# A spectral filter's second transposition through DRAM: rows ordered so that a chunk of frequencies is one store and one load

## The edit

The second transposition's buffer in DRAM gets the shape (8 slots, 112 rows, 4 frequencies, 96 channels). Its rows are the 56 rows of the image in both parts, without the gaps, and ordered by pair of rows, then part, then parity; the columns of the matrix `ma` are reordered for that, so that `inv1` gives 112 columns for a frequency instead of 128, and `down` and `colout` 112 partitions. A chunk's four frequencies are one store, and one load that fills 16 partitions of `rowin`, every eighth one from n on. The fifth frequency of the first chunk has a slot, a small store and a small load of its own. All the loads are issued by SyncE. The rows of the matrix `fi` are reordered to match `rowin`.

```diff
...
 HALVES = [[f for f in chunk if f < KH] for chunk in SPECTRA]
 KEPT = [len(chunk) for chunk in HALVES]
 FIRST = [sum(KEPT[:n]) for n in range(NC2)]
+QUARTER, SLOTS, RP = 4, NC2 + 1, 2 * W
 
 
 FF = 384
...
         colin = [sb(f"colin{i}", [128, NB2, HF]) for i in range(R)]
 
         spec = hid
-        images = [sb(f"images{i}", [C, max(KEPT), 2, 128]) for i in range(R)]
-        colout = [sb(f"colout{i}", [128, max(KEPT), C]) for i in range(R)]
+        images = [sb(f"images{i}", [C, max(KEPT), 2, RP]) for i in range(R)]
+        colout = [sb(f"colout{i}", [RP, max(KEPT), C]) for i in range(R)]
         mirrored = [sb(f"mirrored{i}", [128, 2, HF]) for i in range(R)]
 
         gaps_clear, impulse = sem("gaps_clear"), sem("impulse")
...
                     eng.dma_start(colin[n % R][part * RI:part * RI + W, a:a + split, :], src).then_inc(
                         turn_first if n == 0 and a == 0 else colin_loaded[n % R], 16)
 
-        def load_rows(eng, n, part):
+        def stored(n):
+            return 16 * (n // R + 1) + (16 if n % R == 0 else 0)
+
+        def store_rows(eng, n):
+            eng.dma_start(s.turn_dram[1][n, :, :, :], colout[n % R][:, 0:QUARTER, :]).then_inc(colout_stored[n % R], 16)
+            if n == 0:
+                eng.dma_start(extra_rows([(C, RP), (1, C)]), colout[0][:, QUARTER, :]).then_inc(colout_stored[0], 16)
+
+        def extra_rows(dims):
             dram = s.turn_dram[1]
-            for parity in range(2):
-                src = bass.AP(dram.tensor, dram.offset + ((part * RI + parity) * KHP + FIRST[n]) * C,
-                              [(C, KEPT[n]), (2 * KHP * C, W // 2), (1, C)])
-                at = part * RI + parity * KHP + FIRST[n]
-                eng.dma_start(s.rowin[at:at + KEPT[n], :, :], src).then_inc(s.rows_moved, 16)
+            return bass.AP(dram.tensor, dram.offset + NC2 * RP * QUARTER * C, dims)
+
+        def load_rows(eng, n):
+            dram = s.turn_dram[1]
+            src = bass.AP(dram.tensor, dram.offset + n * RP * QUARTER * C, [(C, 4 * QUARTER), (4 * QUARTER * C, W // 2), (1, C)])
+            eng.dma_start(s.rowin[n:128:SLOTS, :, :], src).then_inc(s.rows_moved, 16)
+            if n == 0:
+                eng.dma_start(s.rowin[NC2:128:QUARTER * SLOTS, :, :], extra_rows([(C, 4), (4 * C, W // 2), (1, C)])).then_inc(
+                    s.rows_moved, 16)
 
         with nc.Block(no_gpsimd_drain=True) as block:
             @block.gpsimd
...
                     load_columns(sp, n)
                 sp.wait_ge(gaps_clear, R + 1)
                 for n in range(NC2):
-                    sp.wait_ge(colout_stored[n % R], 16 * (n // R + 1))
-                    load_rows(sp, n, 0)
-                    if n + 1 < NC2:
-                        load_rows(sp, n, 1)
+                    sp.wait_ge(colout_stored[n % R], stored(n))
+                    load_rows(sp, n)
 
             @block.tensor
             def _(pe):
...
                         for e in range(min(2, KEPT[n] - i)):
                             f = FIRST[n] + i + e
                             for half in range(2):
-                                at = (2 * e + half) * 128
-                                last = nc.tensor.matmul(ps(key)[0:C, at:at + 128],
+                                at = (2 * e + half) * RP
+                                last = nc.tensor.matmul(ps(key)[0:C, at:at + RP],
                                                         spec[n % R][:, i + e, half * C:(half + 1) * C],
-                                                        k["ma"][:, f * 128:(f + 1) * 128], start=True, stop=True)
+                                                        k["ma"][:, f * RP:(f + 1) * RP], start=True, stop=True)
                         last.then_inc(filled(key), 1)
 
                 def down(n):
...
                     take(pe, ("down", n))
                     for i in range(KEPT[n]):
                         for half in range(2):
-                            last = nc.tensor.matmul(ps(("down", n))[:, i * C:(i + 1) * C], images[n % R][:, i, half, :],
+                            last = nc.tensor.matmul(ps(("down", n))[0:RP, i * C:(i + 1) * C], images[n % R][:, i, half, :],
                                                     k["w2f"][0:C, half * C:(half + 1) * C], start=(half == 0),
                                                     stop=(half == 1))
                     last.then_inc(filled(("down", n)), 1)
...
                         if n >= R and i == 0:
                             full(act, ("down", n - R))
                         nc.scalar.activation(images[n % R][:, i:i + count, :, :].rearrange("p f h x -> p (f h x)"),
-                                             ps(key)[0:C, 0:count * 256], ACT.Copy).then_inc(emptied(key), 1)
+                                             ps(key)[0:C, 0:count * 2 * RP], ACT.Copy).then_inc(emptied(key), 1)
 
                 def lowered(n):
                     full(act, ("down", n))
                     if n >= R:
-                        act.wait_ge(colout_stored[n % R], 16 * (n // R))
+                        act.wait_ge(colout_stored[n % R], stored(n - R))
                     nc.scalar.activation(colout[n % R][:, 0:KEPT[n], :].rearrange("p f c -> p (f c)"),
-                                         ps(("down", n))[:, 0:KEPT[n] * C], ACT.Copy).then_inc(emptied(("down", n)), 1)
+                                         ps(("down", n))[0:RP, 0:KEPT[n] * C], ACT.Copy).then_inc(emptied(("down", n)), 1)
                     moved(act, ("down", n))
-                    act.dma_start(s.turn_dram[1][:, FIRST[n]:FIRST[n] + KEPT[n], :],
-                                  colout[n % R][:, 0:KEPT[n], :]).then_inc(colout_stored[n % R], 16)
+                    store_rows(act, n)
 
                 for n in range(NC2):
                     imaged(n)
                     if n:
                         lowered(n - 1)
                 lowered(NC2 - 1)
-                act.wait_ge(gaps_clear, R + 1)
-                act.wait_ge(colout_stored[(NC2 - 1) % R], 16 * ((NC2 - 1) // R + 1))
-                load_rows(act, NC2 - 1, 1)
-
             @block.vector
             def _(dve):
                 link = chain(dve, s.dve_step)
...
                     take(pe, ("inv2", n))
                     if n == 0:
                         stay_warm(nc, s, ps(("inv2", n)), ROWS_WAIT)
-                        pe.wait_ge(s.rows_moved, 64 * NC2)
+                        pe.wait_ge(s.rows_moved, 16 * SLOTS)
                     for e in range(NB2 // 2):
                         last = nc.tensor.matmul(ps(("inv2", n))[0:C, 2 * e * W:2 * (e + 1) * W], s.rowin[:, n * NB2 // 2 + e, :],
                                                 k["fi"][:, :], start=True, stop=True)
...
     "group_sum": (C, C), "alpha": (128, 1), "beta": (128, 1), "ones": (128, 1), "eps": (128, 1),
     "center": (C, C),
     "w1f": (KP, HF), "diag": (128, HF), "impulse": (128, HF), "f1": (128, 128), "fi": (128, 2 * W),
-    "m2": (128, W * 128), "ma": (128, KH * 128), "sign": (128, 1), "w2f": (KP, 2 * C), "shift2": (C, 1),
+    "m2": (128, W * 128), "ma": (128, KH * RP), "sign": (128, 1), "w2f": (KP, 2 * C), "shift2": (C, 1),
     "wk3": (C + 1, C), "wv3": (C + 1, C), "wff3": (C, C), "wq3t": (C, C + 1), "bff3": (C + 1, C),
     "own_head": (C, C),
     "fb1_2": (128, NFT), "fb2_2": (C, 1), "fb1_3": (128, NFT), "fb2_3": (C, 1),
...
         s.dve_step = sem("dve_step")
         s.squares_ready, s.sums_ready, s.std_ready = sem("squares_ready"), sem("sums_ready"), sem("std_ready")
         s.val_dram, s.feat_dram = [nc.dram_tensor(n, [C, T], F32).ap() for n in ("val_dram", "feat_dram")]
-        s.turn_dram = [nc.dram_tensor(f"turn{i}", [128, n, h], F32).ap() for i, (n, h) in enumerate(((W, HF), (KHP, C)))]
+        s.turn_dram = [nc.dram_tensor(f"turn{i}", list(shape), F32).ap()
+                       for i, shape in enumerate(((128, W, HF), (SLOTS, RP, QUARTER, C)))]
         s.quantised = {n: (sb(f"w1q_{n}", [C, FF], F8), sb(f"w2q_{n}", [128, NFT * C], F8)) for n in (2, 3)}
         s.images_cleared, s.twists_loaded = sem("images_cleared"), sem("twists_loaded")
         s.common = [*s.bank_full, *s.bank_read, *s.x_loaded, s.x_stored, s.x_copied, s.gn_moments, s.gn_var,
...
     order, halves = sum(SPECTRA, []), sum(HALVES, [])
     out["f1"] = parts(whole[:, order], -1).astype(np.float32)
     back = parts(whole, 1)[:, 0:W]
-    out["fi"] = np.zeros((2, 2, KHP, 2, W), np.float32)
+    out["fi"] = np.zeros((2, 2, QUARTER, SLOTS, 2, W), np.float32)
     for part in range(2):
         for parity in range(2):
-            out["fi"][part, parity, 0:KH, parity] = back[part * RI:part * RI + W][halves]
+            rows = back[part * RI:part * RI + W][halves]
+            for slot in range(SLOTS):
+                kept = rows[FIRST[slot]:FIRST[slot] + QUARTER] if slot < NC2 else rows[QUARTER:KEPT[0]]
+                out["fi"][part, parity, 0:len(kept), slot, parity] = kept
```

(3 more changed lines are left out.)

## The program it belongs to

```python
def _L2_attn_ref(x, w1, bn1_gamma, ..., r, i, rb, ib, w2, bn2_gamma, ...):
    h = jnp.einsum('bnc,hc->bnh', x, w1)                 # 96 -> 192
    h = jax.nn.relu(_bn(h, bn1_gamma, bn1_beta, bn1_mean, bn1_var))
    X = jnp.fft.fft(h, axis=1, norm='ortho')             # over the 3136 tokens
    rd = jnp.diagonal(r)
    idg = jnp.diagonal(i)
    xr = jax.nn.relu(X.real * rd - X.imag * idg + rb)
    xi = jax.nn.relu(X.imag * rd + X.real * idg + ib)
    y = jnp.fft.ifft(xr + 1j * xi, axis=1, norm='ortho').real.astype(jnp.float32)
    o = jnp.einsum('bnh,ch->bnc', y, w2)                 # 192 -> 96
    return _bn(o, bn2_gamma, bn2_beta, bn2_mean, bn2_var)
...
t = t + _L2_attn_ref(_ln_t(t), ...)
t = t + _L2_ffn_ref(_ln_t(t), ...)
t = t + _L3_attn_ref(_ln_t(t), ...)
t = t + _L3_ffn_ref(_ln_t(t), ...)
```

## Where the time went without the edit

| | before |
|---|---|
| three runs, us | 565.82, 525.4, 520.01 |
| median, us | 525.4 |
| the profiled execution's own time, us | 522.22 |
| its span on the slowest core, us | 520.4 |
| spans of the 8 cores, us | 511.0 to 520.4 |
| mean granted TensorE clock, by core | 0.936 to 0.956 |
| PE, DVE, ACT, POOL busy, share of the span | 89%, 56%, 31%, 11% |
| mean DMA rate over the span | 94 GB/s |

### Its profile

How to read it: one execution, slowest core, us unless ns; L and a number is a source line. 1 busy time by engine, 2 the same in 40 slices (tenths; PEclk the granted TensorE clock), 3 DMA queues, 4 the chain that set the end, 5 groups by cost and what they waited for, 6 DMA issues and landing times. The chain is left out here.

```text
span 520.4 us, 7447 instructions; the slowest of 8 cores (511.0 to 520.4 us)
## 1 busy us (share of the span) xinstructions
PE 460.6 (89%) x2821; PEld 356.0 (68%) x2821; DVE 289.6 (56%) x600; ACT 159.1 (31%) x323; POOL 55.9 (11%) x42
## 2 busy tenths in 40 slices
PE   2899989999999967699998998899899976989983
PEld 1598768768797844345967766776699954858551
DVE  4799799855681553353344219443133301997697
ACT  4410312301201121143421106134022210697395
POOL 7200421000000000006400000400000000120021
PEclk9699998999999989889679899799989996999997
DMA  8800000804074446047950520043856531000002
GB/s 249 280 2 1 0 0 1 217 25 117 1 184 121 114 124 172 1 138 205 337 174 1 129 57 1 2 181 122 229 129 136 105 84 18 2 1 3 0 14 81
DMA packets 33275, 48.92 MB, mean 94 GB/s; under 512 B 5384, under 2 KB 29016, under 8 KB 32408
## 3 DMA queue, kind: packets, MB, share of 16 engines
q1 hardware_dynamic: 32000, 46.93, 32.3%
q10 hardware_dynamic: 1240, 1.51, 0.9%
HBM read 30.26 MB, written 18.17 MB: 93 GB/s over the span
## 5 line engine op out<-in xcount | busy, mean ns | idle before, releaser
L512 PE MATMUL psum<-stream_high,wconv_high 128*98 128x392 f32 (+1 forms) x248 | 81.1, 327 | 0.0
L512 PE MATMUL psum<-stream_low,wconv_high 128*98 128x392 f32 (+1 forms) x248 | 80.0, 323 | 0.0
L512 PE MATMUL psum<-stream_high,wconv_low 128*98 128x392 f32 (+1 forms) x248 | 80.0, 323 | 0.0
L160 PE MATMUL psum<-small_consts 128*128 128x320 f32 x170 | 57.0, 484 | 18.1 <-DMA small_consts<-small_in 9.7
L160 PEld LDWEIGHTS psum<-small_consts 128*128 128x128 f32 x170 | 33.9, 209 | 33.5 <-issue 14.7
L553 PE MATMUL psum<-band,vt 112*32 112x336 f32 (+6 forms) x312 | 40.4, 644 | 6.5 <-DMA band<-image 6.5
L512 PEld LDWEIGHTS psum<-stream_high,wconv_high 128*98 128x98 f32 x248 | 41.6, 168 | 6.0 <-issue 2.2
L512 PEld LDWEIGHTS psum<-stream_low,wconv_high 128*98 128x98 f32 x248 | 41.7, 168 | 3.8
L512 PEld LDWEIGHTS psum<-stream_high,wconv_low 128*98 128x98 f32 x248 | 41.4, 167 | 4.0
L553 PEld LDWEIGHTS psum<-band,vt 112*32 112x32 f32 x312 | 22.3, 131 | 23.9 <-issue 20.8
L757 DVE TENSOR_TENSOR logit<-psum,logit 98x392 f32<-98x392 f32 (+1 forms) x16 | 11.8, 735 | 31.8 <-PE psum L512 31.5
(11 more groups left out here) (266 smaller groups left out, 819.6 us busy)
## 6 DMA issues: line engine op xcount, KB each, us to landing
band<-image SPq DMA_DIRECT2D x30, 224.0 KB, 3.9
image<-prob SPq DMA_DIRECT2D x12, 392.0 KB, 4.3
turn<-rowf SPq DMA_DIRECT2D x6, 768.0 KB, 3.3
colin<-turn SPq DMA_DIRECT2D x12, 336.0 KB
m<-m_in SPq DMA_DIRECT2D x1, 3584.0 KB, 18.0
band<-image SPq DMA_DIRECT2D x12, 176.0 KB, 3.7
ma<-ma_in SPq DMA_DIRECT2D x1, 1856.0 KB, 23.1
band<-taps_in SPq DMA_DIRECT2D x1, 1372.0 KB, 12.0
```

The source lines that it names most:

```text
L160: nc.tensor.matmul(out[:, 0:WARM_COLS], s.k["ident"][:, :], s.small_consts[:, 0:WARM_COLS], start=True, stop=True)
L512: last = nc.tensor.matmul(ps(key)[0:2 * TAPS, 0:2 * pairs * QV], wconv[w][:, first:first + 2 * TAPS], rows if pairs == QC else rows[:, :, ...
```

## Forecast, written ahead of the run

TensorE was taken to set the pace first, then a tail of transfers. With 3.2 us less matmul time and a shorter tail, the inverse starts 11.5 us sooner: from 522.2 to 525.4 to about 511.5 us, range 506 to 517.5.

## Timing with the edit

Run time went down by 1.4%.

| | before | after |
|---|---|---|
| median, us | 523.07 | 515.68 |
| runs, us | 520.01, 520.73, 525.4, 565.82 | 510.48, 515.42, 515.94, 516.62 |
| the profiled execution, us | 522.22 | 515.42 |
| spans of the 8 cores, us | 511.0 to 520.4 | 502.5 to 513.6 |

The run of 565.82 us was a disturbed one; the median in the table still counts it, the ratio does not. The ratio of after to before is 0.9864, 95% interval 0.9821 to 0.9907: 1.4% faster, about 7.1 us (4.9 to 9.3).

A forecast was written before the change was run, and what follows sets the result against it.

The forecast's parts named there:

- Narrower matmuls: Spectrum and projection matmuls: the larger operand width sets TensorE's pace; 112 for 128 takes about 3.2 us off the path.
- The tail before the change: After the last projection at 421.3: copy waits for an old store, last store takes 4.1 us, loads land at 437.7.
- The tail after the change: From projection end at 418.1: copy 0.5, store 2.5, load 3.5, rows there at 424.8; inverse starts near 426.2.
- The danger that its 448 packets would keep the load at 8 to 10 us: Last load bound by small packets, not engine count: gain some 5 us, end near 518; within 2% had 0.25.
- Sixteen DMA engines in place of four: Chunk loads: four engines took about 5 us each; spread over sixteen 1.3 us, with landing about 3.5.
- The cost of partitions eight apart: Loads writing every eighth partition might cost extra, limiting the gain like packet-bound loads; within 2% had 0.25.
- crowding in general: Last store before the change: 4.1 us, against 2.3 for an uncrowded one; 2.5 expected after.
- The stage boundary and the warming matmuls: Before the inverse: warming matmuls, put behind a load issued at 421.2, end at 425.5 to 427.3 and show.
- The warmer clock: Last stage: moves with the earlier inverse start, and a warmer clock there may add half a microsecond.

## Afterwards

### Why the prediction was right in its direction and range, and wrong in its mechanism

The change made the kernel 1.4% faster, 7.1 us, where 11.5 us was forecast. The measured 515.7 us lies inside the forecast range of 506 to 517.5, but near its slow end: a gain of over 2% was given 0.72, and the one within 2% that came was given 0.25. The range held because it was wide enough for a mis-sized term, and not because the steps were right.

**Main cause of the gain:** 4.15 us come from the tail, from the start of the last copy of the filter stage to the first inverse matmul of the late stage (11.45 to 7.3 us, medians of eight cores). Its first part is the last store, which lands in 2.1 us for 4.7, in the main because the loads beside it no longer go to neighbouring partitions: with the place of four-partition loads alone changed from neighbours to eight apart, it landed in 3.0 us for 5.3. One load for a chunk in place of four then keeps the issue of loads from becoming the next delay: with four loads of the same 16 partitions the tail was 10.8 us, with one 7.3. So the warming matmuls begin 2.5 us sooner, and since TensorE has idled less they also run 1.5 us faster, at full clock. 2.7 us come from matmuls 112 columns wide for 128, and 0.4 us from the late stage, which starts at a full clock on every core.

- **Narrower matmuls, 3.2 us forecast: right.** In these shapes the larger of the two operands' widths sets the pace. A chunk's period fell from 6.14 to 5.72 us, 7 x 0.41 = 2.9 us. With 128 columns put back alone the period was 6.14 again and the tail unchanged at 7.3 us.
- **The tail before the change, mis-sized: this is the term that made the forecast 4.4 us too large.** The forecast took 15.7 us from the last copy to the first inverse matmul, with 10.0 us for the last load. These are true of the one core that the page shows. The median of the eight cores was 11.45, and seven had 10.5 to 13.8. On that core the last copy also waited 0.7 us for its buffer, which the median core did not. The forecast sum was 3.2 + 0.7 + (15.7 - 8.1) = 11.5 us; from the median it is 3.2 + (11.45 - 8.1) = 6.6 us, near the 7.1 measured. Four other cores, with tails of 11.2 to 11.8 us, ended within 1.4 us of that core, as they reached their last copy 4.5 to 5.6 us later; its own long tail could not be cashed in beyond them.
- **The tail after the change, nearly right.** 8.1 us from copy to inverse were forecast, 7.3 measured. The store landed in 2.1 us (2.5 forecast), and the load had landed by 5.65 us after the copy began, some 3.0 us after its issue (3.5 forecast), as the kernel without the warming matmuls showed. The danger that its 448 packets would keep the load at 8 to 10 us did not come, though the total of 515.7 lies not far from the 518 named for it.
- **Sixteen DMA engines in place of four as the cause: wrong in the main.** The low plateau of the DMA share was read rightly as narrow loads. But with four loads for a chunk that fill 16 partitions each, the tail was 10.8 us; with four that fill 4 partitions each, eight apart, 11.6; with one load, 7.3. So in this order width is worth 0.8 us and the number of loads 3.5. With partitions eight apart SyncE takes about 0.6 us to issue a load whatever its size, and the eight loads of the last two chunks stand in line behind stores 1.57 us apart. With two of the last four issued by ScalarE the tail fell from 11.6 to 10.25 us. The kernel before did not have this delay: its issues took 0.35 to 0.39 us, and SyncE's last one began 0.5 us after the last store had landed. What it had was the slow store of the next point.
- **The cost of partitions eight apart, named as a danger: the sign is the other way.** With four-partition loads and two of the last four issued by ScalarE, neighbours instead of every eighth partition made the last store land in 5.3 us for 3.0 and the tail 12.95 us for 10.25. This is the slow store that the forecast put down to crowding in general. Only the issue of a load is dearer with partitions eight apart, 0.61 us for 0.24 at the least.
- **The stage boundary and the warming matmuls end the tail: right, but for another reason.** The forecast tied the start of the warming matmuls to the issue of the last load, 2.8 us behind it; they came 3.0 us behind it, which is luck. What held them were the filler matmuls of the stage before: after the change all cores show 7.3 us, the fillers end 4.3 us after the copy began, then 1.3 us of barrier, and 1.7 us of warming before the inverse. With half the fillers the warming matmuls began 0.85 us earlier, but on five cores they then ran at a lower clock, and the median tail was 7.2. Without the three warming matmuls the tail was 5.65 us and the late stage no longer than with them, so 1.65 us of the possible gain are left there.
- **The warmer clock, half a microsecond forecast: it was more.** The warming matmuls fell from 3.35 to 1.85 us, since TensorE idles 1.3 us before them for 3.2 to 4.9, and the late stage took 0.4 us less. Up to 1.5 us of the 4.15 are the clock's.

The tried kernels lead from the tail before to the tail after by one change at a time but for the first step: 11.45, then 12.95 with 112 columns and the new order in DRAM, 10.25 with partitions eight apart, 11.6 with all loads issued by SyncE, 10.8 with 16 partitions a load, 7.3 with one load for a chunk.

Not settled is that first step, 1.5 us more than the kernel before. Its chunks come 0.41 us closer together, which gives a line of loads less time to drain. Its four neighbours are also not quite those of before: the last chunk's lie at 24 to 27 of every 32 partitions, where before they lay at 25 to 28. Neither was tried apart. The old distance between rows in DRAM, tried with four-partition loads, made no difference (tail 11.55 for 11.6 us).

### What to carry to other kernels

Before pricing a tail, read it on all cores: the one on the page is the slowest, and a wait that differs from core to core is partly what made it so; the other cores close behind it cap what its wait can give back. Count the transfers that an engine must issue between the last two arrivals, as at 0.35 to 0.6 us each they can become a queue of their own. Here one load of many scattered partitions beat several of neighbours, and several scattered ones gained little. When a wait in front of TensorE gets shorter, look for the fillers and warming matmuls sized for the old wait, since they become the next limit.

### What was not expected of the hardware

- A load's issue on SyncE, when not held up, took 0.53 us with 448 packets into 16 partitions and 0.53 to 0.61 us with 112, with partitions eight apart; with 112 packets into four neighbours the shortest took 0.24 us.
- Loads into four neighbouring partitions slowed a store on another queue from 3.0 to 5.3 us, and their packets took 29 ns for 22.7.
- After 2.6 us without matmuls the clock fell on some cores and held on others: six warming matmuls took 1.85 us on three of them and 2.27 to 3.48 on five; after 1.3 us it held on all eight.
